# Values ahead of the value rows in self-attention, and a cross-attention pipeline of three stages instead of four

## The chip, the cores and the metric

The kernel runs on one core of one Trainium2 chip. The metric is the device time of one execution in microseconds (us). Each time below belongs to this one core. TensorE appears as PE (its matmuls) and PEld (its weight loads), VectorE as DVE, ScalarE as ACT, GpSimd as POOL, SyncE as SP.

## The reference, cut to what matters

Four models run one after the other on x (4 batches, 512 positions, 256 features) with a context of 4 x 64 x 192: a four-layer state-space stack (L0), and three transformer layers (L1, L2, L3). Each transformer layer is self-attention, cross-attention on the context, and a feed-forward part. In the kernel these three are l = 0, 1, 2. All have 16 heads; the heads of l = 0 are 16 wide, those of l = 1 and 2 are 64 wide. Of such a layer this matters:

```python
h = _layernorm(x, ln1_g, ln1_b)
x = _attention(h, h, sa_wq, sa_wk, sa_wv, sa_wo, sa_bo) + x
h = _layernorm(x, ln2_g, ln2_b)
x = _attention(h, cond_emb, ca_wq, ca_wk, ca_wv, ca_wo, ca_bo) + x
...
scores = jnp.einsum('bihd,bjhd->bhij', q, k) * scale
attn = jax.nn.softmax(scores, axis=-1)
out = jnp.einsum('bhij,bjhd->bihd', attn, v).reshape(B, S, D_ATTN)
return out @ wo + bo
```

## The kernel before, in words

Everything is float32 and stays in SBUF between the layers. The state-space stack is the first 2.5 ms; the change does not touch it. Each engine then runs its own program for the three transformer layers, and the order on an engine is exactly the order in which its program is written. The engines meet only through semaphores. A wait holds back everything behind it on the same engine.

**Self-attention** goes over 32 steps per layer, `it = 0..31` (4 batches of 8 head pairs), and each step over four query tiles `i = 0..3`, numbered `n = 4*it + i`. At each n TensorE issues `scores(n + 2)` (L1010) and `turn(n - 1)` (the transposes of the probabilities, L1020). VectorE takes the row maxima (L1402), the inverses (L1408) and copies the transposes (L1417); ScalarE does the exponentials (L1247); GpSimd scales the probabilities (L957). `values(it, 0)` at i = 3 and `values(it - 1, 1)` at i = 1 multiply the transposed probabilities by V (L1034). `project("q")` and `project("k")` (L989) at i = 0 and i = 1 make Q and K of the next tile, `value_rows` (L998) at i = 3 makes V of the tile four further on, and `finish` (L1044) is the output projection. q, k, `value_rows` and `finish` all write one PSUM bank, `B_J`. So each waits in `take` until the bank was emptied by the one before: by VectorE after q (L1394) and `finish` (L1429), by ScalarE after k (L1230) and `value_rows` (L1238). The order of these uses is in `pj_uses`. `values(it, 0)` also waits (s_at) until VectorE has taken the last output (L1424).

For l = 1 and 2 a tile is one step, so value rows and q follow each other in each step in which there are value rows (28 of 32). For l = 0 a tile is two steps (`PPT` is 2): value rows are made in the even steps up to it = 22 (12 of them), and q comes at i = 0 of the next step.

**Cross-attention** goes over steps `at`, one head pair each, as a pipeline across the engines. With it for the head pair: TensorE does `query` (L1107; each step for l = 1, 2, each second step for l = 0), `scores(it)` (L1116), `turn(it)` (four transposes, L1125), `values(it)` (L1133) and, in steps 4 and 5 of each eight, `finish` (L1142: 16 matmul instructions for l = 1, 2, and 8 for l = 0). VectorE does `shift(it)` (row maximum L1476 and subtraction L1478), `normalise(it)` (sum L1485, reciprocal L1487, multiplication L1489), the query's bias (L1465) and the residual addition `add` (L1495). ScalarE does `exps(it)` (L1293), `turned(it)` (copy of the transposes, L1299) and `output(it)` (L1308). In step `at` VectorE runs `normalise(at - 2)`, `query`, `shift(at - 1)`, in this order, before and after the change. TensorE ran `query`, `turn(at - 3)`, `scores(at - 1)`, `values(at - 4)`. `finish(b, 1)` has to wait until `add(b, 0)` has emptied PSUM bank 1.

Of the kernel before, what the change touches and what calls it, by code (L numbers as in the profile page):

```python
# [684 lines left out]
NP = HP  # L685
NITS = NB * NP
# [6 lines left out]
PPT = tuple(h // 2 for h in HPT)  # L693
# [37 lines left out]
def transformer_layers(nc, hT, IDENT, vecs, whp, wo_d, wff_d, ctx_t, ones, out):  # L731
    ctx = ExitStack()
    with ctx:
# [62 lines left out]
        def wo_of(l, c):  # L796
            return WO[:, c, 0:NTL[l] * D].rearrange("p (h m) -> p h m", h=NTL[l])
# [78 lines left out]
        with nc.Block() as block:  # L876
# [84 lines left out]
            def _(pe):  # L961
# [16 lines left out]
                def self_attention(l):  # L978
# [78 lines left out]
                    for it in range(NITS):  # L1057
                        tt = it // PPT[l]
                        first, last = it % PPT[l] == 0, it % PPT[l] == PPT[l] - 1
                        for i in range(QT):  # L1060
                            n = it * QT + i
                            if last and tt + 1 < ALLT[l] and i < 2:
                                project("qk"[i], tt + 1)
                            if n + 2 < NN:
                                scores(n + 2)
                            if n:
                                turn(n - 1)
                            if i == 1 and it:
                                values(it - 1, 1)
                            if i == 2 and it >= NP and 1 <= it % NP <= KD:  # L1070
                                finish(it // NP - 1, it % NP - 1)
                            if i == 3 and first and tt + QT < ALLT[l]:
                                value_rows(tt + QT)
                            if i == 3:
                                values(it, 0)
                    turn(NN - 1)
                    values(NITS - 1, 1)
                    for m in range(KD):
# [20 lines left out]
                def cross_attention(l):  # L1099
                    wo = wo_of(l, 1)  # L1100

                    def query(tt):
                        b, t = tt // NTL[l], tt % NTL[l]
                        pe.wait_ge(s_hn, START + (3 * l + 1) * NB + b + 1)
                        pe.wait_ge(s_cqr, START + TBASE[l] + tt)
                        for k in range(KD):
                            mm = pe.matmul(PS[:, 0, :], w_tile(l, 0, t, k), HN[:, k, b * S0:(b + 1) * S0],  # L1107
                                           start=(k == 0), stop=(k == KD - 1))
                        mm.then_inc(s_cq, 1)

                    def scores(it):
                        e, tt = l * NITS + it, it // PPT[l]
                        pe.wait_ge(s_cqr, START + TBASE[l] + tt + 1)
                        pe.wait_ge(s_cx, START + (e - 1 if it >= 2 else l * NITS))
                        for qt in range(QT):
                            mm = pe.matmul(PS[:, 2 + it % 2, qt * P:(qt + 1) * P], QC[:, tt % 2, qt * P:(qt + 1) * P],  # L1116
                                           KB[:, it % NP, it // NP, :], start=True, stop=True)
                        mm.then_inc(s_cc, 1)

                    def turn(it):  # L1120
                        e = l * NITS + it
                        pe.wait_ge(s_cp, START + e + 1)
                        pe.wait_ge(s_ctr, START + (e - 1 if it >= 2 else l * NITS))
                        for qt in range(QT):
                            mm = pe.transpose(PS[:, 4 + it % 2, qt * P:(qt + 1) * P], PB[:, it % 2, qt * P:(qt + 1) * P], IDENT[:, :])  # L1125
                        mm.then_inc(s_ct, 1)

                    def values(it):
                        e, tt = l * NITS + it, it // PPT[l]
                        pe.wait_ge(s_ctr, START + e + 1)  # L1130
                        if it % PPT[l] == 0:
                            pe.wait_ge(s_ca, START + TBASE[l] + (tt - 1 if tt >= 2 else 0))
                        pe.matmul(PS[:, 6 + tt % 2, :], VB[:, it // NP, it % NP, :], PTC[:, it % 2, :],  # L1133
                                  start=(it % PPT[l] == 0), stop=(it % PPT[l] == PPT[l] - 1)).then_inc(s_co, 1)

                    def finish(b, m):
                        i = b * KD + m
                        pe.wait_ge(s_x, START + l * XADD + NB * KD + i)
                        pe.wait_ge(s_ca, START + TBASE[l] + (b + 1) * NTL[l])
                        pe.wait_ge(s_wo[1], 64 * (l + 1))  # L1140
                        for t in range(NTL[l]):
                            mm = pe.matmul(PS[:, 1, :], wo[:, t, m * P:(m + 1) * P], ATT[:, b % 2, t, :],  # L1142
                                           start=(t == 0), stop=(t == NTL[l] - 1))
                        mm.then_inc(s_op, 1)

                    pe.wait_ge(s_rstd, START + (3 * l + 2) * NB)
                    pe.wait_ge(s_cse, START + SBASE[l + 1])
                    for at in range(NITS + 4):
                        if at < NITS and at % PPT[l] == 0:
                            query(at // PPT[l])  # L1150
                        if 0 <= at - 3 < NITS:
                            turn(at - 3)
                        if 0 <= at - 1 < NITS:
                            scores(at - 1)
                        if 0 <= at - 4:
                            values(at - 4)
                        if NP + 4 <= at < NITS and at % NP in (4, 5):
                            finish(at // NP - 1, at % NP - 4)
                    for m in range(KD):
                        finish(NB - 1, m)  # L1160

# [45 lines left out]
            def _(act):  # L1207
# [82 lines left out]
                def cross_attention(l):  # L1290
                    def exps(it):
                        act.wait_ge(s_cx, START + l * NITS + it + 1)
                        act.activation(PB[:, it % 2, :], PB[:, it % 2, :], ACT.Exp).then_inc(s_ce, 1)  # L1293

                    def turned(it):
                        e = l * NITS + it
                        act.wait_ge(s_ct, START + e + 1)
                        act.wait_ge(s_co, START + (e - 1 if it >= 2 else l * NITS))
                        act.activation(PTC[:, it % 2, :], PS[:, 4 + it % 2, :], ACT.Copy).then_inc(s_ctr, 1)  # L1299

                    def output(it):
                        tt = it // PPT[l]
                        b, t = tt // NTL[l], tt % NTL[l]
                        act.wait_ge(s_co, START + l * NITS + it + 1)
                        if b >= 2 and t == 0:
                            act.wait_ge(s_x, START + l * XADD + NB * KD + (b - 1) * KD)
                        c = V_BV + NP + t * PPT[l]
                        act.activation(ATT[:, b % 2, t, :], PS[:, 6 + tt % 2, :], ACT.Identity,  # L1308
                                       bias=VEC[:, l % 2, c:c + 1]).then_inc(s_ca, 1)
                    for at in range(NITS + 4):  # L1310
                        if 0 <= at - 3 < NITS:
                            turned(at - 3)
                        if at >= 4 and (at - 4) % PPT[l] == PPT[l] - 1:
                            output(at - 4)
                        if 0 <= at - 1 < NITS:
                            exps(at - 1)

# [32 lines left out]
            def _(dve):  # L1350
# [107 lines left out]
                def cross_attention(l):  # L1458
# [33 lines left out]
                    def add(b, m):  # L1492
                        c = V_BO + KD + m
                        dve.wait_ge(s_op, START + l * NB * KD + b * KD + m + 1)
                        dve.scalar_tensor_tensor(out=xv[:, m, b, :], in0=PS[:, 1, :], scalar=VEC[:, l % 2, c:c + 1],  # L1495
                                                 in1=xv[:, m, b, :], op0=ALU.add, op1=ALU.add).then_inc(s_x, 1)

                    for at in range(NITS + 2):
                        if at >= 2:
                            normalise(at - 2)  # L1500
                        if at < NITS and at % PPT[l] == 0:
                            query(at // PPT[l])
                        if 0 <= at - 1 < NITS:
                            shift(at - 1)
                        if NP + 5 <= at < NITS and at % NP in (5, 6):
                            add(at // NP - 1, at % NP - 5)
                    for m in range(KD):
                        add(NB - 1, m)

# [146 lines left out]
```

## Time and profile before

| | us |
|---|---|
| median of 3 runs | 5563.23 (5558.73 to 5564.69) |
| the profiled execution | 5558.73 |
| its span, from the first to the last instruction | 5556.9 |
| self-attention of l = 1, from its first projection on | 3409 to about 4056 |
| cross-attention, first to last `scores`, l = 0 | 3110.57 to 3248.86 |
| cross-attention, first to last `scores`, l = 1 | 4088.73 to 4263.57 |

The profile is of one execution. A row of the timeline shows a start, a duration, the engine, the source line, and in brackets the idle time of that engine just before it with what ended the idle time. A matmul's end is modelled, so distances are best taken from start to start.

### The profile page before, as it was taken

How to read it: one execution, taken by the hardware profiler on the slowest of the kernel's cores; microseconds unless marked ns; L12 is line 12 of the kernel's file. 1: busy time of each engine (PE TensorE's matmuls, PEld its weight loads, DVE VectorE, ACT ScalarE, POOL GpSimd, SP SyncE). 2: the span in 40 equal slices, each digit the busy share in tenths (PEclk: the TensorE clock that was granted, in tenths of full speed). 3: DMA queues.
4: the chain of work that ended last, by engine and by line, in shares of the span. 5: the costliest groups of instructions: out<-in, count | busy, mean ns of one | idle time of the engine just before them, and what ended most of it. 6: DMA issues, size and time to landing. Idle time of an engine off the chain costs nothing.

```text
span 5556.9 us, 53704 instructions
## 1 busy us (share of the span) xinstructions
PE 4975.5 (90%) x18992; PEld 2622.2 (47%) x18992; DVE 3927.1 (71%) x3924; ACT 2267.3 (41%) x3972; POOL 2552.2 (46%) x1292
## 2 busy tenths in 40 slices
PE   5888888888888888867999899999999999999999
PEld 3455554545454544433444444444444444444444
DVE  2999999999999999984667643666555155665641
ACT  3545554454555555423444323333333133333321
POOL 1555555555555555554778002666600046665000
PEclk9999999999999999998999999999999999999999
DMA  2334444344333343331000010000001000001000
GB/s 79 142 132 145 145 143 145 140 143 142 142 140 143 138 142 141 132 110 36 1 1 24 16 38 1 1 1 1 34 13 39 0 1 1 1 1 46 1 1 15
DMA packets 94439, 376.70 MB, mean 68 GB/s; under 512 B 13024, under 2 KB 14432, under 8 KB 91232
## 3 DMA queue, kind: packets, MB, share of 16 engines
q1 hardware_dynamic: 94176, 373.26, 19.0%
q8 instruction: 157, 2.57, 0.2%
q14 instruction: 106, 0.87, 0.1%
HBM read 369.94 MB, written 3.28 MB: 67 GB/s over the span
## 4 chain that ended last, share of the span: by engine, by line
PE 44%; DVE 6%; POOL 2%; issue 1%; ACT 1%; DMA 0%; SPq 0%; DVEq 0%; ACTq 0%
PE PS L1010 6%; PE PS L1020 6%; PE PS L1034 6%; PE PS L989 5%; PE PS L1176 5%; PE PS L1185 3%; PE PS L998 3%; PE PS L1044 3%; PE PS L1142 2%; POOL PA L957 2%; PE PS L968 1%; DVE PA L1478 1%; DVE CST L1485 1%; DVE CST L1476 1%; PE PS L975 1%
## 5 line engine op out<-in xcount | busy, mean ns | idle before, releaser
L561 POOL TENSOR_TENSOR UH<-UH,BC 128x1152 f32<-128x1152 f32 x512 | 1343.5, 2624 | 1123.2 <-DVE U L620 1123.2
L957 POOL TENSOR_SCALAR PA<-PA,INV 128x512 f32<-128x512 f32 x768 | 1190.6, 1566 | 1177.6 <-DVE INV L1408 1177.6
L357 PE MATMUL Y<-UH,ident_sb 128*128 128x512 f32 (+1 forms) x3072 | 1175.4, 526 | 270.5 <-POOL UH L561 215.3
L628 DVE TENSOR_TENSOR_SCAN UH<-DA,U 128x1152 f32<-128x1152 f32 x512 | 1307.2, 2553 | 21.2 <-ACT DA L507 3.8
L357 PEld LDWEIGHTS Y<-UH,ident_sb 128*128 128x128 f32 x3072 | 591.1, 203 | 894.6 <-issue 568.0
L1247 ACT ACTIVATE PA<-PS,NMX 128x512 f32<-128x512 f32 x768 | 521.0, 683 | 1019.1 <-DVE NMX L1402 1006.7
L507 ACT ACTIVATE DA<-DT,NEGA 128x575 f32<-128x575 f32 x1024 | 722.9, 764 | 485.1 <-DVEq L612 261.0
L620 DVE TENSOR_TENSOR U<-DTX,BC 128x1152 f32<-128x1152 f32 x512 | 701.5, 1370 | 60.3 <-DVE stream L642 8.0
L1402 DVE TENSOR_REDUCE NMX<-PS 128x2 f32<-128x1024 f32 x384 | 468.1, 1220 | 296.8 <-PE PS L1010 296.8
L1417 DVE COPY VP<-PS 128x512 f32<-128x512 f32 x768 | 491.9, 681 | 15.2 <-PE PS L1020 14.7
L1020 PEld LDWEIGHTS PS<-ident_sb,PA 128*128 128x128 f32 x3072 | 329.4, 142 | 317.3 <-issue 176.2
L1020 PE MATMUL PS<-ident_sb,PA 128*128 128x128 f32 x3072 | 438.4, 282 | 9.6 <-POOL PA L957 8.7
L1010 PE MATMUL PS<-QK 64*128 64x512 f32 (+1 forms) x1536 | 435.9, 645 | 4.7 <-issue 2.5
L1034 PE MATMUL PS<-VP 128*64 128x256 f32 (+1 forms) x3072 | 373.3, 385 | 2.7 <-DVE VP L1417 2.5
L989 PE MATMUL PS<-HN,W 128*128 128x512 f32 x640 | 309.8, 606 | 5.1 <-DVEq L1397 2.9
L313 PE MATMUL PAIR<-HN,WA 128*128 128x288 f32 x1024 | 279.8, 417 | 20.9 <-DVE HN L588 6.2
L1176 PE MATMUL PS<-HN,VP 128*128 128x512 f32 x640 | 288.6, 592 | 4.5 <-issue 4.5
L1034 PEld LDWEIGHTS PS<-VP 128*64 128x64 f32 (+1 forms) x3072 | 191.9, 128 | 168.4 <-issue 57.6
L313 PE MATMUL PAIR<-XPAD,DG 128*128 128x288 f32 x1024 | 259.7, 406 | 3.3 <-ACTq L457 1.8
L1394 DVE TENSOR_SCALAR QK<-PS,VEC 128x512 f32<-128x512 f32 x80 | 64.8, 810 | 273.4 <-PE PS L989 273.4
L1519 DVE SCALAR_TENSOR_TENSOR QK<-PS,VEC,QK 128x512 f32<-128x512 f32 x64 | 48.1, 751 | 250.2 <-ACT QK L1326 250.2
L313 PEld LDWEIGHTS PAIR<-HN,WA 128*128 128x128 f32 x1024 | 189.1, 195 | 73.0 <-ACTq L452 7.3
(124 smaller groups left out, 5176.4 us busy)
## 6 DMA issues: line engine op xcount, KB each, us to landing
BC<-bc_rows SPq DMA_DIRECT2D x512, 576.0 KB, 3.7
WA<-mamba_a SPq DMA_DIRECT2D x16, 1421.0 KB, 7.5
W<-pair_w SPq DMA_DIRECT2D x6, 3072.0 KB, 10.5
WB<-mamba_b SPq DMA_DIRECT2D x16, 514.0 KB, 5.0
VP<-ff_w SPq DMA_DIRECT2D x2, 3072.0 KB
WO<-out_w SPq DMA_DIRECT2D x4, 1024.0 KB
stream<-x_t SPq DMA_DIRECT2D x2, 1024.0 KB, 6.7
VP<-ff_w SPq DMA_DIRECT2D x2, 1024.0 KB
```

Of the source, the lines that this page charges most:

```text
L313: mm = pe.matmul(PAIR[0:out_rows, a, 0:HT], lhs, rhs(a), start=start, stop=stop)
L357: mm = pe.matmul(Y[:, a:b], IDENT[:, :], UH[:, SLOT[j], a:b], start=(s == 0), stop=(s == DS - 1), skip_group_check=True)
L507: ins = act.activation(DA[:, j % NDA, c * T + 1:(c + 1) * T], DT[:, bass.ds(par * (KI * T) + cc * T + 1, T - 1)], ACT.Exp, scale=NEGA[:, b ...
L561: pool.tensor_tensor(h, h, BC[:, j % NBB, 1, :].unsqueeze(1).broadcast_to([P, HK, T]), ALU.mult).then_inc(s_hc, 1)
L620: dve.tensor_tensor(u, x, BC[:, j % NBB, 0, :].unsqueeze(1).broadcast_to([P, HK, T]), ALU.mult).then_inc(s_u, 1)
L628: dve.tensor_tensor_scan(UH[:, SLOT[j], :], DA[:, j % NDA, :], U[:, 0:HC], 0.0, ALU.mult, ALU.add).then_inc(s_scan, 1)
L957: pool.tensor_scalar(PR[:, n % 3, j, :], PR[:, n % 3, j, :], INV[:, n % 4, j:j + 1], None, ALU.mult).then_inc(s_ps, 1)
L989: mm = pe.matmul(PS[:, B_J, :], w_tile(l, "qk".index(kind), t, k), HN[:, k, b * S0:(b + 1) * S0], start=(k == 0), stop=(k == KD - 1))
L1010: mm = pe.matmul(PS[:, B_S + 2 * (n % 2) + j, :], Q[r:r + HW[l], tt % 2, qt * P:(qt + 1) * P], K[r:r + HW[l], tt % 2, :], start=True, stop ...
L1020: mm = pe.transpose(PS[:, B_T + j, kt * P:(kt + 1) * P], PR[:, n % 3, j, kt * P:(kt + 1) * P], IDENT[:, :])
L1034: mm = pe.matmul(PS[r:r + HW[l], B_V, half * 256:(half + 1) * 256], VT[:, tt // QT % 2, kt, c:c + HW[l]], PT[:, hh % 2, kt, j, :], start=( ...
L1176: mm = pe.matmul(PS[:, 2 * (f % 2) + g, :], w1[:, k, c:c + P], HN[:, k, b * S0:(b + 1) * S0], start=(k == 0), stop=(k == KD - 1))
```

## The change

In self-attention, at i = 3, TensorE issues `values(it, 0)` ahead of `value_rows(tt + QT)` instead of behind it. In cross-attention the distance between stages is cut: `turn` runs two steps behind the step counter instead of three and `values` three instead of four, and within a step TensorE's order becomes `query`, `values`, `turn`, `scores`. ScalarE's `turned` and `output` and the output projection with its addition move one step earlier, and the loop has 35 steps instead of 36.

```diff
@@ self_attention, TensorE
                             if i == 1 and it:
                                 values(it - 1, 1)
+                            if i == 3:
+                                values(it, 0)
                             if i == 2 and it >= NP and 1 <= it % NP <= KD:
                                 finish(it // NP - 1, it % NP - 1)
                             if i == 3 and first and tt + QT < ALLT[l]:
                                 value_rows(tt + QT)
-                            if i == 3:
-                                values(it, 0)
@@ cross_attention, TensorE
-                    for at in range(NITS + 4):
+                    for at in range(NITS + 3):
                         if at < NITS and at % PPT[l] == 0:
                             query(at // PPT[l])
-                        if 0 <= at - 3 < NITS:
-                            turn(at - 3)
+                        if 0 <= at - 3:
+                            values(at - 3)
+                        if 0 <= at - 2 < NITS:
+                            turn(at - 2)
                         if 0 <= at - 1 < NITS:
                             scores(at - 1)
-                        if 0 <= at - 4:
-                            values(at - 4)
-                        if NP + 4 <= at < NITS and at % NP in (4, 5):
-                            finish(at // NP - 1, at % NP - 4)
+                        if NP + 3 <= at < NITS and at % NP in (3, 4):
+                            finish(at // NP - 1, at % NP - 3)
@@ cross_attention, ScalarE
-                    for at in range(NITS + 4):
-                        if 0 <= at - 3 < NITS:
-                            turned(at - 3)
-                        if at >= 4 and (at - 4) % PPT[l] == PPT[l] - 1:
-                            output(at - 4)
+                    for at in range(NITS + 3):
+                        if at >= 3 and (at - 3) % PPT[l] == PPT[l] - 1:
+                            output(at - 3)
+                        if 0 <= at - 2 < NITS:
+                            turned(at - 2)
                         if 0 <= at - 1 < NITS:
                             exps(at - 1)
@@ cross_attention, VectorE
-                        if NP + 5 <= at < NITS and at % NP in (5, 6):
-                            add(at // NP - 1, at % NP - 5)
+                        if NP + 4 <= at < NITS and at % NP in (4, 5):
+                            add(at // NP - 1, at % NP - 4)
```

## Rows read from the trace of the kernel before

**Rows 1.** The page: busy time, share of the span, instructions.

```profile
PE 4975.5 (90%) x18992; PEld 2622.2 (47%) x18992; DVE 3927.1 (71%) x3924; ACT 2267.3 (41%) x3972; POOL 2552.2 (46%) x1292
```

**Rows 2.** Busy time by stretch, self-attention l = 1: us, PE, PEld, DVE, ACT, POOL, clock.

```profile
3409.00:4056.00 647.00, 635.77 (x3118) 310.71 (x3118) 379.16 (x601) 234.53 (x594) 397.04 (x256) 1.00 0.03 11
```

**Rows 3.** Timeline, self-attention l = 1, i = 3 with value rows, then without.

```profile
3954.36 1.23 PE L1020 MATMUL PS<-ident_sb,PA 128*128 128x128 f32 x8
...
3955.43 1.88 PE L998 MATMUL PS<-W,HN 128*128 128x512 f32 x4
...
3957.24 1.95 PE L1034 MATMUL PS<-VP 128*64 128x256 f32 x16
...
3958.04 0.59 ACT L1238 ACTIVATE VP<-PS 128x512 f32<-128x512 f32 x1
3959.12 1.98 PE L989 MATMUL PS<-HN,W 128*128 128x512 f32 x4
...
3971.94 1.23 PE L1020 MATMUL PS<-ident_sb,PA 128*128 128x128 f32 x8
...
3973.20 1.95 PE L1034 MATMUL PS<-VP 128*64 128x256 f32 x16
```

**Rows 4.** Timeline, start of self-attention l = 0: value rows, then q at once.

```profile
2559.60 1.98 PE L998 MATMUL PS<-W,HN 128*128 128x512 f32 x4 [0.73 <-ACTq L1240]
...
2562.32 1.98 PE L989 MATMUL PS<-HN,W 128*128 128x512 f32 x4 [0.73 <-ACTq L1240]
```

**Rows 5.** Timeline, cross-attention l = 1, one regular step.

```profile
4174.47 0.68 DVE L1476 TENSOR_REDUCE CST<-PS 128x8 f32<-128x512 f32 x1
...
4176.49 0.60 PE L1125 MATMUL PS<-ident_sb,PA 128*128 128x128 f32 x4
...
4176.93 1.06 PE L1116 MATMUL PS<-KB,PA 128*128 128x128 f32 x8
...
4177.53 0.69 DVE L1489 TENSOR_TENSOR PA<-PA,CST 128x512 f32<-128x512 f32 x1
...
4178.86 0.68 DVE L1476 TENSOR_REDUCE CST<-PS 128x8 f32<-128x512 f32 x1
```

**Rows 6.** Timeline, cross-attention l = 0: first scores; last turn and last scores.

```profile
3110.57 1.35 PE L1116 MATMUL PS<-KB,PA 128*128 128x128 f32 x8 [2.18 <-DVE PA L1465]
...
3248.36 0.66 PE L1125 MATMUL PS<-ident_sb,PA 128*128 128x128 f32 x4 [0.81 <-DVE PA L1489]
3248.86 1.06 PE L1116 MATMUL PS<-KB,PA 128*128 128x128 f32 x8
```

**Rows 7.** Timeline, cross-attention l = 1: first scores, a step with finish, the end.

```profile
4088.73 1.92 PE L1116 MATMUL PS<-KB,PA 128*128 128x128 f32 x8
...
4196.48 1.06 PE L1116 MATMUL PS<-KB,PA 128*128 128x128 f32 x8
...
4197.58 0.69 DVE L1476 TENSOR_REDUCE CST<-PS 128x8 f32<-128x512 f32 x1 [0.52 <-PE PS L1116]
...
4199.71 7.13 PE L1142 MATMUL PS<-ATT,WO 128*128 128x512 f32 x16 [1.31 <-DVE stream L1495]
...
4206.68 1.88 PE L1107 MATMUL PS<-HN,W 128*128 128x512 f32 x4
...
4263.57 1.06 PE L1116 MATMUL PS<-KB,PA 128*128 128x128 f32 x8
...
4269.70 0.69 DVE L1489 TENSOR_TENSOR PA<-PA,CST 128x512 f32<-128x512 f32 x1
4270.45 0.66 PE L1125 MATMUL PS<-ident_sb,PA 128*128 128x128 f32 x4 [2.16 <-DVE PA L1489]
...
4273.74 7.11 PE L1142 MATMUL PS<-ATT,WO 128*128 128x512 f32 x16 [0.82 <-issue]
```

**Rows 8.** Cross-attention l = 0: a finish, and the clock (seventh number) meanwhile.

```profile
3162.49 5.40 PE L1142 MATMUL PS<-ATT,WO 128*128 128x512 f32 x8 [2.02 <-DVE stream L1495]
...
3163.00:3164.00 1.00, 1.00 (x2) 0.33 (x1) 0.93 (x3) 0.00 (x0) 0.00 (x0) 0.50 0.00 0
```

## The prediction

> **What bounds the kernel now.** I read the page first: TensorE is busy 90% of the span, VectorE 71% [rows 1]. Such a share is a mean over stages, so next the busy time by stretch, for the two stages that the change touches. In self-attention TensorE is busy 635.77 of 647 us and everybody else far less [rows 2]: its order of instructions is the path, and any wait put into it lengthens the stage. Then the timeline of single steps, to see which wait ends last, and there the two stages differ.
>
> In self-attention TensorE runs turn, value rows, values, q without a hole: starts at 3954.36, 3955.43, 3957.24, 3959.12 [rows 3]. The reader is to see what lies under the values: they start 1.81 us after the value rows and run 1.88 us to the start of q, and meanwhile ScalarE empties the shared bank (its copy starts at 3958.04), so q finds it free. Where nothing lies between, at the start of the stage, q starts 2.72 us after the value rows, 0.73 of it idle, released by ScalarE's program [rows 4].
>
> In cross-attention of l = 1 a regular step takes 4.39 us (row maximum at 4174.47, the next at 4178.86). VectorE's row sets it: maximum, subtraction, wait for the exponential, sum, reciprocal, multiplication, query bias. Turn and scores (4176.49, 4176.93) belong to other head pairs than the one VectorE normalises at 4177.53 [rows 5]. That is what the distance of three steps buys: VectorE never waits for TensorE in a regular step. For l = 0, with a query only in each second step, 31 steps take 138.29 us (3110.57 to 3248.86), 4.46 each with the `finish` steps among them [rows 6].
>
> **Part 1, self-attention.** Nothing is added or removed; two neighbours swap. The values now start where tail steps, which have no value rows, start them: 1.26 us after the turn (3971.94 to 3973.20) instead of the 1.07 that the value rows take (3954.36 to 3955.43) [rows 3]. The 0.19 is the wait for the last output, in VectorE's queue behind the copies; value rows covered it. Values run 1.88, then value rows, and q comes 2.72 behind them [rows 4] since its cover is gone. From turn to q: 1.26 + 1.88 + 2.72 = 5.86 against 3959.12 - 3954.36 = 4.76, so 1.10 more. ScalarE's exponentials are done by then (its copy started 3958.04 with them ahead of it [rows 3]; new value rows end after 3959), so they add nothing. Where `finish` stood at i = 2, or in step 0, the output is long taken and the 0.19 falls away: 0.91.
>
> Behind q on TensorE stand the scores, for which the maxima, exponentials and GpSimd wait; in the timeline each of them is idle at that point, so they slide along and absorb nothing. Count: l = 1 and 2 have 28 value rows, 21 x 1.10 + 7 x 0.91 = 29.5 each; l = 0 has 12, 9 x 1.10 + 3 x 0.91 = 12.6. Sum 71.6. Bounds: 68 x 0.73 = 50 (only the idle of [rows 4]) and 68 x 1.10 = 75. I take 71, the start-to-start sum. Something earlier in return? The halves of the probabilities' buffer come free 1.8 us sooner, but VectorE's copies wait for the turn, not for that buffer, so zero.
>
> **Part 2, cross-attention.** Now `turn(at - 2)` stands ahead of `scores(at - 1)` on TensorE and needs `normalise(at - 2)` of the same step; VectorE's `shift(at - 1)` needs these scores; the next normalisation needs that shift. That is one ring through all engines: scores to maximum 1.10 (4196.48 to 4197.58) [rows 7]; maximum to multiplication 3.06 (4174.47 to 4177.53, exponential within) [rows 5]; multiplication to turn 0.75 (4269.70 to 4270.45) [rows 7]; turn to scores 0.50 (3248.36 to 3248.86) [rows 6]. Sum 5.41 us per step, against 4.39 and, for l = 0, less than 4.46. TensorE's query and values come ahead of the turn and fit under the ring: 16 instructions on 512 columns took 6.97 from start to start of what follows, restart included [rows 7], so 0.43 each; four and two make 2.6, and 4.91 - 0.9 = 4.0 is there (scores hold TensorE 0.9: 1.06 less the overlap with what follows). VectorE's query bias runs under turn and scores. ScalarE's `output` and `turned` end before its next exponential is due (the shift has yet to come), so that reorder costs nothing; without this cover it would be at most one copy per step, 0.59 us by the like one in [rows 3].
>
> Steps with `finish`, three pairs per layer. First of a pair: scores 0.90, 16 x 0.43 = 6.86, query 1.72, values 0.86, turn 0.43: 10.77; for l = 0 (8 instructions) 7.34. Second: it waits for `add`, 3.23 after the scores start (4196.48 to 4199.71), then 6.97 to the query (4206.68) [rows 7], 1.72, 0.86, 0.43: 13.21; for l = 0, with no query in that step, 3.23 + 3.44 + 0.86 + 0.43 = 7.96. The first interval is longer by its slow scores, 1.92 instead of 1.06 [rows 7] and, for l = 0, 1.35 [rows 6]: 6.27 and 5.70.
>
> l = 1 and 2: 6.27 + 24 x 5.41 + 3 x (10.77 + 13.21) = 208.05, before 4263.57 - 4088.73 = 174.84 [rows 7]: +33.2. The end is shorter: last scores to last finish took 10.17 (4263.57 to 4273.74); now 1.10 + 3.06 + 0.75 and 3.29 from turn to finish (4270.45 to 4273.74) = 8.20: -2.0. So +31.2 each. l = 0: 5.70 + 24 x 5.41 + 3 x (7.34 + 7.96) = 181.44, before 138.29: +43.2, less 2.0: +41.2. Together +103.6. Bounds: -6 (the shorter ends alone, if the ring is no ring) and +103.6 plus 96 x 0.59 = 160 (ScalarE's reorder uncovered).
>
> **The clock.** In steps of l = 0 without a query TensorE now waits from about 1.8 to 4.9 us after the scores start, 3.1 us, twelve times; before the second `finish` of each pair about 2.3 us, nine times. In the trace a wait of 2.02 us before such a `finish` was followed by granted clock 0.50, the 1.2 GHz level, and its 8 instructions took 5.40 us instead of 8 x 0.43 = 3.44: 1.9 lost [rows 8]. Elsewhere a wait as long passed without a fall (2.16 us before the last turn of l = 1 [rows 7]). Zero falls is one bound, 21 x 1.9 = 40 the other; I take half, +20. The Trainium skill (TensorE: Matmul & The Clock Gate, Loop structure matters more than you think) says: "Whether your matmuls stay warm is determined by your loop nest". By it the new waits could bring the low clock throughout; the trace agrees at one `finish` and not at the last turn.
>
> **Sum.** 71 + 104 + 20 = +195 on the profiled execution's 5558.73 (span 5556.9), which gives 5754; that execution was 4.5 below the median of its three runs, so 5758. DMA: SP's loads wait for projections and values, which come later by as much as their stage is stretched; each next load has a cross-attention stage of 175 us or more to hide in, so zero.
>
> **Rivals.**
> - Part 1 hidden: ScalarE releases the bank faster in mid-stage than at its start. For: only the start of the stage shows the hand-over bare. Against: the copy cannot start before the value rows end, and the 0.73 stood before each of four projections in a row. Only +124: 5687.
> - Part 2 hidden: TensorE gets the turn sooner because VectorE waits less. Against: every link of the ring is a measured distance. Only part 1: +71: 5634.
> - The clock falls in regular steps of all layers (72 steps more at 1.9 us, +137): 5895. Against: for l = 1 and 2 the wait left in a regular step is 1.4 us, and the wait of 1.31 before `finish` passed at full clock (its instructions at 0.43) [rows 7].
> - Faster: VectorE's wait for the exponential, an estimated 0.59 us (a ScalarE instruction of that shape [rows 3]) in each of 93 steps, goes away, since less stands ahead of it on ScalarE (`turned` of an older pair no more), and the ends are 6 us shorter: -61, 5502. It decides only if turn and scores are ready within VectorE's present 4.39 us, that is if the ring were shorter by 1.02; and in [rows 5] the exponential depends on the subtraction alone.
> - Nothing measurable: both waits fall into idle time of a path elsewhere. Against: 635.77 of 647 busy [rows 2].
>
> **How the numbers follow.** Forecast 80%; part 1 hidden 6, part 2 hidden 5, low clock throughout 4, faster 2, nothing 2, other 1. A difference of under 0.2% (11 us) is what a measurement of this kernel can't tell from none. Low end: 50 + 98 and no clock fall gives 5711, taken to 5700 toward the first rival; high end: the clock's bound 40 instead of 20 gives 5778, taken to 5800. Outside lie the rivals, about 18 in 100. Faster 0.02, same 0.02, slower 0.96.
>
> **What would show it.** In the changed profile: q's L989 in steps with value rows with about 0.7 us idle released by ScalarE's program; its starts 2.72 after L998; row maxima L1476 5.4 us apart in all three layers, each with an idle of over 1 us released by L1116; turn L1125 always released by L1489; the last scores of l = 1 about 208 us after the first; self-attention of l = 1 29 to 30 us longer; low clock stretches in cross-attention of l = 0. Wrong if L1476 keeps its 4.39 us, or q follows value rows without a hole, or the clock falls in l = 1.

## The result and the profile after

| | before | after |
|---|---|---|
| median, us | 5563.47 (4 runs, 5558.73 to 5564.69) | 5767.15 (4 runs, 5765.01 to 5771.17) |
| ratio to before | | 1.0368, 95% interval 1.0352 to 1.0385 |
| the profiled execution, us | 5558.73 | 5772.53 |
| its span, us | 5556.9 | 5770.7 |

The change makes the kernel 3.7% slower. The prediction was 5758 (5700 to 5800). Each trace below is of one execution: for the kernel before it is the shortest on record (5558.73), for the change the longest (5772.53). So the spans differ by 213.8 us, the medians by 203.7. The first thing to read is the page's line of busy times, which answers to [rows 1]:

```profile
PE 5049.1 (87%) x18992; PEld 2658.1 (46%) x18992; DVE 3934.4 (68%) x3924; ACT 2275.0 (39%) x3972; POOL 2549.6 (44%) x1292
```

The instruction counts are those of before. The span is 213.8 us longer, and PE is busy 73.6 us longer although it does the same instructions: about two thirds of the loss is waiting (140 us), one third is matmuls that take longer. (The value rows of self-attention are busy 6.7 us longer in all, 1.99 us instead of 1.88 in rows like those below, though the clock is full there; so not all of the 73.6 is clock.) The groups by line say who waits, for the q and k projections, the transposes and the output projection of cross-attention:

```profile
L989 PE MATMUL PS<-HN,W 128*128 128x512 f32 x640 | 309.8, 606 | 54.9 <-ACTq L1240 52.0 <-DVEq L1397 2.9
L1142 PE MATMUL PS<-ATT,WO 128*128 128x512 f32 x320 | 164.9, 672 | 24.5 <-DVE stream L1495 22.0 <-issue 2.5
L1125 PE MATMUL PS<-ident_sb,PA 128*128 128x128 f32 x384 | 66.3, 298 | 121.7 <-DVE PA L1489 121.6
```

and in the kernel before:

```profile
L989 PE MATMUL PS<-HN,W 128*128 128x512 f32 x640 | 309.8, 606 | 5.1 <-DVEq L1397 2.9 <-ACTq L1240 2.2
L1142 PE MATMUL PS<-ATT,WO 128*128 128x512 f32 x320 | 144.4, 602 | 18.9 <-DVE stream L1495 16.4 <-issue 2.5
L1125 PE MATMUL PS<-ident_sb,PA 128*128 128x128 f32 x384 | 59.0, 276 | 20.6 <-DVE PA L1489 20.6
```

The last numbers are the idle time before the group and what ended it. The projections now wait 49.8 us more, for ScalarE's program; the transposes wait 101.1 us more, for VectorE's multiplication. The output projection waits only 5.6 us more but is busy 20.5 us longer at the same 320 instructions: it runs partly at a lower clock.

**Self-attention.** Busy time by stretch (us, PE, PEld, DVE, ACT, POOL, clock, DMA share, GB/s) for l = 1, which answers to [rows 2]:

```profile
3500.00:4115.00 615.00, 591.97 (x2938) 291.70 (x2936) 358.35 (x566) 220.92 (x565) 385.47 (x249) 1.00 0.02 6
```

PE is now busy 591.97 of 615 us, where it was 635.77 of 647. The timeline of i = 3 with value rows, which answers to [rows 3]:

```profile
4058.62 1.23 PE L1020 MATMUL PS<-ident_sb,PA 128*128 128x128 f32 x8
4059.88 1.95 PE L1034 MATMUL PS<-VP 128*64 128x256 f32 x16
4061.76 1.99 PE L998 MATMUL PS<-W,HN 128*128 128x512 f32 x4
4064.48 1.98 PE L989 MATMUL PS<-HN,W 128*128 128x512 f32 x4 [0.73 <-ACTq L1240]
```

Turn to q is 4064.48 - 4058.62 = 5.86 us, where it was 4.76 [rows 3]; q sits idle 0.73 behind the value rows, as at the start of the stage [rows 4]. Behind a `finish` the output is long taken, and turn to values is 1.02 instead of 1.26:

```profile
4014.88 1.09 PE L1020 MATMUL PS<-ident_sb,PA 128*128 128x128 f32 x8
4015.90 1.95 PE L1034 MATMUL PS<-VP 128*64 128x256 f32 x16
```

From first to last `scores` (L1010) the stage takes 498.9 us for l = 0 (486.1 before) and 613.5 for l = 1 and for l = 2 (583.5 before in both): +12.8, +30.0, +30.0. The granted clock stays at 1.00 in the stretch of l = 1 above.

**Cross-attention.** A regular step of l = 1 in the timeline, which answers to [rows 5]:

```profile
4209.23 0.66 PE L1125 MATMUL PS<-ident_sb,PA 128*128 128x128 f32 x4 [1.28 <-DVE PA L1489]
...
4209.73 1.06 PE L1116 MATMUL PS<-KB,PA 128*128 128x128 f32 x8
...
4210.82 0.69 DVE L1476 TENSOR_REDUCE CST<-PS 128x8 f32<-128x512 f32 x1 [0.92 <-PE PS L1116]
...
4213.89 0.69 DVE L1489 TENSOR_TENSOR PA<-PA,CST 128x512 f32<-128x512 f32 x1
...
4214.64 0.66 PE L1125 MATMUL PS<-ident_sb,PA 128*128 128x128 f32 x4 [1.28 <-DVE PA L1489]
...
4215.13 1.06 PE L1116 MATMUL PS<-KB,PA 128*128 128x128 f32 x8
```

Here the ring can be read off: scores to maximum 1.09, maximum to multiplication 3.07, multiplication to turn 0.75, turn to scores 0.49, together 5.40. PE and VectorE now wait for each other in every step. First to last `scores`, against [rows 6, 7]: l = 0 194.23 us (138.29 before), l = 1 212.53 (174.84), l = 2 211.72 (174.85).

The steps with `finish` and the drain are where the clock comes in. A drain here is the end of a stage, in which the last head pair goes through the engines with nothing behind it. The second `finish` of a pair in l = 1 and the end of that layer in the timeline, which answer to [rows 7]:

```profile
4258.34 1.06 PE L1116 MATMUL PS<-KB,PA 128*128 128x128 f32 x8
4261.56 8.83 PE L1142 MATMUL PS<-ATT,WO 128*128 128x512 f32 x16 [2.17 <-DVE stream L1495]
4270.23 1.88 PE L1107 MATMUL PS<-HN,W 128*128 128x512 f32 x4
...
4406.04 1.91 PE L1116 MATMUL PS<-KB,PA 128*128 128x128 f32 x8
...
4411.81 1.11 PE L1125 MATMUL PS<-ident_sb,PA 128*128 128x128 f32 x4 [2.69 <-DVE PA L1489]
...
4413.61 2.08 PE L1133 MATMUL PS<-PA,VB 128*128 128x512 f32 x2 [0.69 <-ACT PA L1299]
4416.51 9.88 PE L1142 MATMUL PS<-ATT,WO 128*128 128x512 f32 x16 [0.82 <-issue]
```

and the clock (seventh number) at the start of that `finish`, as in [rows 8]:

```profile
4262.00:4265.00 3.00, 3.00 (x4) 1.01 (x3) 1.12 (x3) 0.00 (x0) 0.00 (x0) 0.50 0.00 0
```

After a wait of 2.17 us the granted clock is at 0.50, the 1.2 GHz level, from early in the `finish` on, and the `finish` takes 8.83 us instead of 7.13. In the drain TensorE's work from the last scores to the last `finish` runs at least partly at that level: the scores take 1.91 instead of 1.06, the transposes 1.11 instead of 0.66, the last `finish` 9.88 instead of 7.11.

### The profile page after: what moved, and what is told of

Read it like the earlier page. It is cut to its first block, busy times and chain, and to the rows that moved or that the text cites. A ratio compares the mean times of both kernels' runs of the same rounds, so it can differ in the third digit from the quotient of the medians.

```text
span 5770.7 us, 53704 instructions
## 1 busy us (share of the span) xinstructions
PE 5049.1 (87%) x18992; PEld 2658.1 (46%) x18992; DVE 3934.4 (68%) x3924; ACT 2275.0 (39%) x3972; POOL 2549.6 (44%) x1292
## 3 DMA queue, kind: packets, MB, share of 16 engines
q8 instruction: 157, 2.57, 0.2%
## 4 chain that ended last, share of the span: by engine, by line
PE 45%; DVE 6%; POOL 2%; ACT 2%; issue 1%; DMA 0%; SPq 0%; ACTq 0%; DVEq 0%
PE PS L1010 6%; PE PS L1020 6%; PE PS L1034 6%; PE PS L989 5%; PE PS L1176 5%; PE PS L1185 3%; PE PS L1142 3%; PE PS L998 3%; PE PS L1044 2%; POOL PA L957 2%; PE PS L1116 2%; PE PS L1125 1%; DVE CST L1476 1%; DVE PA L1478 1%; PE PS L968 1%; DVE PA L1489 1%
## 5 line engine op out<-in xcount | busy, mean ns | idle before, releaser
L1010 PE MATMUL PS<-QK 64*128 64x512 f32 (+1 forms) x1536 | 435.4, 644 | 4.8 <-issue 2.5
L989 PE MATMUL PS<-HN,W 128*128 128x512 f32 x640 | 309.8, 606 | 54.9 <-ACTq L1240 52.0
```

The source lines that it names most:

```text
L989: mm = pe.matmul(PS[:, B_J, :], w_tile(l, "qk".index(kind), t, k), HN[:, k, b * S0:(b + 1) * S0], start=(k == 0), stop=(k == KD - 1))
L1010: mm = pe.matmul(PS[:, B_S + 2 * (n % 2) + j, :], Q[r:r + HW[l], tt % 2, qt * P:(qt + 1) * P], K[r:r + HW[l], tt % 2, :], start=True, stop ...
```

## The experiments

Each time is a median, with a ratio and its 95% interval against the kernel before on the same chip (5563.23 for the first four, 5563.05 for the last three).

**Part 1 alone.** Cross-attention as before; the change is only this:

```diff
+                            if i == 3:
+                                values(it, 0)
                             if i == 2 and it >= NP and 1 <= it % NP <= KD:
                                 finish(it // NP - 1, it % NP - 1)
                             if i == 3 and first and tt + QT < ALLT[l]:
                                 value_rows(tt + QT)
-                            if i == 3:
-                                values(it, 0)
```

> Only part 1: in self-attention values ahead of value rows; cross-attention as before. Theory (q has lost its cover): +71 to +75 us on 5563.5, so about 5637; q's L989 in the 68 steps with value rows idle 0.73 us each, starts 2.72 us behind L998. Rival (in the full change the cost sits in cross-attention alone and the swap is hidden): within 10 us of 5563.5.

Measured 5635.75 us, ratio 1.0130 (1.0116 to 1.0144): +72.5. Self-attention of l = 2 takes 613.5 us; first to last `scores` of its cross-attention is 174.0 (174.8 in l = 1), as before within 1 us. Part 1 costs what the count said, and it is not hidden.

**Part 2 alone.** Self-attention as before, cross-attention as in the change.

```diff
@@ self_attention, TensorE, against the change
-                            if i == 3:
-                                values(it, 0)
                             if i == 2 and it >= NP and 1 <= it % NP <= KD:
                                 finish(it // NP - 1, it % NP - 1)
                             if i == 3 and first and tt + QT < ALLT[l]:
                                 value_rows(tt + QT)
+                            if i == 3:
+                                values(it, 0)
```

> Only part 2: cross-attention with the shorter distances and turn ahead of scores; self-attention as before. Theory: the two parts add up, 5767 - 73 = 5694, with row maxima L1476 5.41 us apart in regular steps of all three layers and the same falls of the clock as in the full change, give or take. Rival (the parts share a cost, such as the clock): under 5680 or over 5710.

Measured 5695.3, ratio 1.0237 (1.0224 to 1.0251): +132.1. Self-attention of l = 1 and 2 takes its 583.5 us, first to last `scores` of cross-attention 212.7 in l = 2. The two parts add up: 72.5 + 132.1 = 204.6 against 203.7 for both.

**Is it the ring?** Part 2 alone, with the three-stage distance, but PE issues `scores(at - 1)` ahead of `turn(at - 2)`. The turn still waits for `normalise(at - 2)`, but the scores no longer stand behind it.

```diff
@@ cross_attention, TensorE, against part 2 alone
-                        if 0 <= at - 2 < NITS:
-                            turn(at - 2)
                         if 0 <= at - 1 < NITS:
                             scores(at - 1)
+                        if 0 <= at - 2 < NITS:
+                            turn(at - 2)
```

> As the cross-only kernel, three stages, but within a step TensorE issues scores(at-1) ahead of turn(at-2). Theory (the cost is the ring turn, scores, shift, normalise, which this opens): back to 4.39 us a step for l = 1 and 2, and 5563 +- 5 us in all. Rival (the shorter distance itself costs, since the turn comes one step after its scores): steps stay above 5 us, 5650 or more.

Measured 5574.38, ratio 1.0021 (1.0012 to 1.0029): of 132 us, 121 are gone. The regular step of l = 1:

```profile
4113.39 1.05 PE L1116 MATMUL PS<-KB,PA 128*128 128x128 f32 x8
...
4114.31 0.66 PE L1125 MATMUL PS<-ident_sb,PA 128*128 128x128 f32 x4
...
4114.89 0.68 DVE L1476 TENSOR_REDUCE CST<-PS 128x8 f32<-128x512 f32 x1
```

The turn follows the scores with no idle time, and neither does the row maximum wait; scores come each 4.39 us again, as before. So the loss lay in the order of two neighbours on PE at this distance, not in the distance of three stages as such. The 11 us over were not expected. In the profiled execution (5563.94, the fastest of the 11) the two finish intervals and the two behind them take 32.0 us in l = 1 (10.86 + 12.77 + 3.91 + 4.47) and 31.1 in the kernel before (10.77 + 12.35 + 3.91 + 4.05); for l = 0, 23.2 and 21.35. With three such groups in each layer that is 0.9 x 6 + 1.9 x 3 = 11 us lost on `finish`. But the runs of this kernel reach from 5563.94 to 5583.22, with mean clocks of 0.962 to 0.957, while 15 runs of the kernel before, taken with them, lie within 3 us, and the fastest one has these losses too. How much of the 11 us above is `finish` and how much clock isn't settled.

**What the clock costs, first attempt.** The whole change, and in each step of l = 0 without a query three extra multiplications of two instructions each, ahead of the turn's wait, into the bank that the turn then overwrites. They leave the result as it is.

```diff
@@ cross_attention, TensorE, turn(it), against the change
-                        pe.wait_ge(s_cp, START + e + 1)
                         pe.wait_ge(s_ctr, START + (e - 1 if it >= 2 else l * NITS))
+                        for r in range(3 if PPT[l] == 2 and it % 2 == 1 else 0):
+                            pe.matmul(PS[:, 4 + it % 2, :], ONES[:, :], HN[:, 0, 0:512], start=True, stop=True)
+                        pe.wait_ge(s_cp, START + e + 1)
```

> The full change, and for l = 0, in each step without a query, three extra matmuls of 512 columns (6 instructions at 0.43, 2.6 us) into the bank that the turn is about to overwrite, in the place where TensorE only waited for the normalisation; results unchanged. Theory (the 12.8 us by which first to last scores of l = 0 exceed the ring's 181.4 are the low clock): these 12.8 us go, some 2 to 4 at the end of the stage too, 5750 to 5755. Rival (the excess is another wait, or work in that gap lengthens the ring): 5767 or more.

Measured 5765.16, ratio 1.0365 (1.0349 to 1.0381): 2 us less than the change, where 12 to 17 were expected. First l = 0 by stretch in the change and here (PE's busy time is the second number, the clock the seventh):

```profile
3126.00:3345.00 219.00, 160.70 (x579) 90.72 (x580) 113.36 (x188) 49.67 (x80) 6.96 (x2) 0.86 0.05 20
```

```profile
3127.00:3345.00 218.00, 184.84 (x678) 100.22 (x679) 115.17 (x189) 53.37 (x84) 6.96 (x2) 0.97 0.06 25
```

The clock rose from 0.86 to 0.97, and the regular steps of l = 0, up to 6.27 us in the change, are 5.41 and 5.47 from the third on, but for the last (5.88). Then the timeline at a second `finish` of l = 0:

```profile
3189.88 5.40 PE L1144 MATMUL PS<-ATT,WO 128*128 128x512 f32 x8 [2.17 <-DVE stream L1497]
3195.12 1.02 PE L1135 MATMUL PS<-PA,VB 128*128 128x512 f32 x2
3195.98 2.74 PE L1124 MATMUL PS<-HN,ONES 128*128 128x512 f32 x6
3198.55 0.60 PE L1127 MATMUL PS<-ident_sb,PA 128*128 128x128 f32 x4
```

Behind the second `finish` of a pair PE doesn't wait at all, so there the extra instructions (L1124) stood on the path, 3198.55 - 3195.98 = 2.57 us three times; and the fall at the `finish` itself (5.40 for 8 instructions) stayed in two of the three; over all layers 6 of 9 second finishes fell here, 8 of 9 in the change. The edit had a second cost: with the turn's two waits in the other order a regular step of l = 1 and 2 takes 5.47 us instead of 5.41, in some 50 steps 3 us. Without 7.7 and 3 it would, by this count, have been at 5754, where it was expected.

**Second attempt.** No extra instructions in those three steps, and two of the same kind (four instructions) in the wait ahead of each second `finish`, in all layers.

```diff
@@ cross_attention, TensorE, against the first attempt
-                        for r in range(3 if PPT[l] == 2 and it % 2 == 1 else 0):
+                        for r in range(3 if PPT[l] == 2 and it % 2 == 1 and not (it > NP and it % NP == 3) else 0):
...
+                        if NP + 3 <= at < NITS and at % NP == 4:
+                            for r in range(2):
+                                pe.matmul(PS[:, 4 + (at - 1) % 2, :], ONES[:, :], HN[:, 0, 0:512], start=True, stop=True)
                         if NP + 3 <= at < NITS and at % NP in (3, 4):
                             finish(at // NP - 1, at % NP - 3)
```

> The full change with matmuls that only fill waits, results unchanged: the three of the earlier kernel (l = 0, steps without a query, now not in the steps with a finish, where they stood on the path at 2.57 us each), and in all layers two of 512 columns (1.72 us) in the wait before the second finish of each pair. Theory (the clock falls in these waits and costs 1.7 to 1.8 us at eight of nine finishes and some 7 us in the other steps of l = 0): intervals of scores with the second finish back to 13.2 and 8.0 us, in all 15 to 22 us less than 5767, so 5745 to 5752. Rival (the long finishes are no matter of the clock): 5767 or more.

Measured 5748.39, ratio 1.0333 (1.0317 to 1.0349), 18.8 us less than the change. The same `finish` in l = 1:

```profile
4246.19 1.06 PE L1116 MATMUL PS<-KB,PA 128*128 128x128 f32 x8
4247.09 1.88 PE L1161 MATMUL PS<-HN,ONES 128*128 128x512 f32 x4
4249.42 7.13 PE L1144 MATMUL PS<-ATT,WO 128*128 128x512 f32 x16 [0.45 <-DVE stream L1500]
4256.39 1.88 PE L1107 MATMUL PS<-HN,W 128*128 128x512 f32 x4
```

It starts 3.23 us after the scores, as in the change, so nothing is delayed; only the idle time is filled, and the 16 instructions take 7.13 us instead of 8.83. None of the nine second finishes falls. This interval is 13.21 us, the predicted one, where it was 14.9; in l = 0 it is 8.06 instead of 9.75, and first to last `scores` of l = 0 takes 183.76 instead of 194.23. More instructions in less time: what was missing was the clock. Between first and last `scores` the three layers take 10.5, 3.1 and 2.2 us less than in the change, although their regular steps carry the 0.06 of the first attempt. In the drains of l = 1 and 2 nothing was added. In l = 0 the last turn is one of those with extra instructions, so this drain shows what the clock costs there:

```profile
3312.60 2.74 PE L1124 MATMUL PS<-HN,ONES 128*128 128x512 f32 x6
...
3315.44 0.66 PE L1127 MATMUL PS<-ident_sb,PA 128*128 128x128 f32 x4
...
3318.74 3.67 PE L1144 MATMUL PS<-ATT,WO 128*128 128x512 f32 x8 [0.82 <-issue]
```

Behind the extra instructions the granted clock is 1.00. Turn to `finish` takes 3.30 us and the `finish` 3.67; in the change they take 4.70 and 5.97 in this place, at 0.50.

**Can the hand-over of the bank be covered again?** Part 1 alone, with PE's scores moved between the value rows and q (and VectorE's row maximum ahead of the q copy to match), so that q finds the bank empty.

```diff
@@ self_attention, TensorE, against part 1 alone
-                            if last and tt + 1 < ALLT[l] and i < 2:
-                                project("qk"[i], tt + 1)
+                            if last and tt + 1 < ALLT[l] and i == 1:
+                                project("k", tt + 1)
                             if n + 2 < NN:
                                 scores(n + 2)
+                            if last and tt + 1 < ALLT[l] and i == 0:
+                                project("q", tt + 1)
@@ self_attention, VectorE
-                            if last and tt + 1 < ALLT[l] and i == 0:
-                                query(tt + 1)
...
                             if n + 2 < NN:
                                 shift(n + 2)
+                            if last and tt + 1 < ALLT[l] and i == 0:
+                                query(tt + 1)
```

> Part 1 alone, and at i = 0 TensorE issues scores(n + 2) ahead of project q (VectorE takes the maxima ahead of the q copy, to match). Theory (the 73 us of part 1 are 0.91 of missing cover and 0.19 of waiting for the last output): the scores, 1.06 us, are a new cover between value rows and q, so q's idle of 0.73 goes in all 68 steps, and about 51 x 0.19 = 10 us are left: 5565 to 5580. Rival (the loss is in the order of values and value rows itself, for example value rows that come too late for their readers): 5625 or more.

Measured 5600.87, ratio 1.0067 (1.0053 to 1.0081): 35 of the 73 us come back, fewer than expected. The timeline:

```profile
3503.06 1.22 PE L1020 MATMUL PS<-ident_sb,PA 128*128 128x128 f32 x8
3504.31 1.95 PE L1034 MATMUL PS<-VP 128*64 128x256 f32 x16
3506.19 1.98 PE L998 MATMUL PS<-W,HN 128*128 128x512 f32 x4
3508.11 1.13 PE L1010 MATMUL PS<-QK 64*128 64x512 f32 x4
3509.16 1.98 PE L989 MATMUL PS<-HN,W 128*128 128x512 f32 x4
3510.99 1.04 PE L1020 MATMUL PS<-ident_sb,PA 128*128 128x128 f32 x8
...
3511.19 0.81 DVE L1396 TENSOR_SCALAR QK<-PS,VEC 128x512 f32<-128x512 f32 x1 [0.68 <-PE PS L989]
...
3512.11 1.98 PE L989 MATMUL PS<-HN,W 128*128 128x512 f32 x4
3514.03 1.13 PE L1010 MATMUL PS<-QK 64*128 64x512 f32 x4
```

and turn and k in the kernel before:

```profile
3962.09 1.09 PE L1020 MATMUL PS<-ident_sb,PA 128*128 128x128 f32 x8
3963.02 1.88 PE L989 MATMUL PS<-HN,W 128*128 128x512 f32 x4
```

The idle time ahead of q is gone (scores at 3508.11, q at 3509.16). But the bank has one more hand-over a little later: VectorE's copy of q runs from 3511.19 to 3512.00, and k, the next user, starts at 3512.11, 1.12 us behind the turn; before, it was 3963.02 - 3962.09 = 0.93 in the same place. From the turn of i = 3 to the scores behind k it is 10.97 us here (3503.06 to 3514.03), 10.47 before and 11.57 in the change. So the wait moved to the next user and became smaller. Of the 0.50 that is left, this accounts for 0.19. Another 0.18 is the wait for the last output, which was expected to stay (turn to values 1.25 us, where turn to value rows was 1.07). The rest is spacing: value rows and k each take 1.92 to the scores behind them instead of 1.81.

**A better version.** The kernel before, with its four stages and its self-attention; PE's scores ahead of its turn, and VectorE's normalisation at the end of its step, so that it isn't due until the exponential is done.

```diff
@@ cross_attention, TensorE, against the kernel before
+                        if 0 <= at - 1 < NITS:
+                            scores(at - 1)
                         if 0 <= at - 3 < NITS:
                             turn(at - 3)
-                        if 0 <= at - 1 < NITS:
-                            scores(at - 1)
@@ cross_attention, VectorE
-                        if at >= 2:
-                            normalise(at - 2)
                         if at < NITS and at % PPT[l] == 0:
                             query(at // PPT[l])
                         if 0 <= at - 1 < NITS:
                             shift(at - 1)
                         if NP + 5 <= at < NITS and at % NP in (5, 6):
                             add(at // NP - 1, at % NP - 5)
+                        if at >= 2:
+                            normalise(at - 2)
```

> The kernel before with its four-stage cross-attention, reordered the other way: TensorE issues scores(at-1) ahead of turn(at-3), and VectorE runs query, shift(at-1), add, and then normalise(at-2), so that it no longer stands waiting for the exponential (0.66 us a step). Theory (what sets a step is the longest ring or row, not the number of stages): VectorE's row falls from 4.39 to about 3.8, TensorE's own 3.9 to 4.0 takes over; about 19 steps x 0.4 for each of l = 1 and 2 and 0.25 x 25 for l = 0, so 5540 to 5548. Rival (another wait takes its place, such as the turn before the shift): 5560 or more.

Measured 5544.24, ratio 0.9968 (0.9955 to 0.9980): 18.8 us faster than the kernel before. A regular step of l = 1:

```profile
4166.28 1.05 PE L1116 MATMUL PS<-KB,PA 128*128 128x128 f32 x8
...
4167.17 0.60 PE L1125 MATMUL PS<-ident_sb,PA 128*128 128x128 f32 x4
...
4167.88 0.69 DVE L1476 TENSOR_REDUCE CST<-PS 128x8 f32<-128x512 f32 x1 [0.21 <-PE PS L1125]
...
4169.21 0.67 DVE L1485 TENSOR_REDUCE CST<-PA 128x8 f32<-128x512 f32 x1
...
4170.19 1.05 PE L1116 MATMUL PS<-KB,PA 128*128 128x128 f32 x8
```

The step is 3.91 us instead of 4.39: the sum (L1485) has no idle time ahead of it, while in the kernel before VectorE sat 16.7 us in 24 steps of this layer, 0.70 each, waiting for the exponential there. First to last `scores` of l = 1 takes 165.4 us instead of 174.84. For l = 0 it gives nothing (139.38 against 138.29, and 1.7 of the latter is a fall of the clock [rows 8]): pairs of steps take 7.69 us instead of 8.07, but the steps around `finish` take that back (8.98, 2.19, 6.16 behind the first `finish` interval, against 9.63, 2.19, 3.91). The two reorderings were not run one by one, so which of them brings how much is not shown.

## Why the prediction came out as it did

**What bounds the kernel:** held. In self-attention the order on PE sets the time, and the wait put into it came out in full. In cross-attention VectorE's row of 4.39 us set the step before; now the ring through both engines does.

**Part 1, +71.6:** held. The spans give 12.8 + 30.0 + 30.0 = 72.8, the kernel with this part alone 72.5; the 0.73 idle and the 5.86 from turn to q are in the rows, and behind a `finish` it is 0.24 less (0.19 predicted). The rival "part 1 hidden" falls by the same row. The lower bound of 50 is the idle time alone, and that stands in the groups (49.8 more ahead of L989); the other third is start-to-start distance that no idle column shows: the output wait and the loss of overlap at each restart.

**Part 2, the ring, +103.6:** the mechanism and the step time held: 5.40 measured, 5.41 predicted, each link within 0.01. (The idle time before the row maximum is 0.92 in such a step, where the prediction looked for over 1, and the first interval of l = 1, put at 6.27 for slow scores, took 5.41.) The first `finish` of a pair takes 10.77 or 10.78 in l = 1 and 7.34 in l = 0 with the clock kept, as predicted. The kernel with scores ahead of the turn shows that it is this ring and not another: with the link from turn to scores open, the step goes back to 4.39. "Part 2 hidden" fell with it.

**The ends, -2.0 in each layer:** wrong, as part of the same sum. From the last scores to the last `finish` it is 4416.51 - 4406.04 = 10.47 us, 8.20 predicted, 10.17 before. The chain of 8.20 was put together from durations at full clock, and the drain of the changed kernel doesn't run at it (last scores 1.91 instead of 1.06, turn 1.11 instead of 0.66, the last two instructions of values 2.08). Where the extra instructions kept the clock up behind the slow scores of l = 0, turn to `finish` took the predicted 3.3 us. The shorter pipeline saves its links and the clock takes them back.

**The clock, +20:** this term was mis-sized; it came to about 36 in the profiled execution. The prediction also named a fall of the clock in l = 1 as a sign of being wrong, and that sign came: all three second finishes of l = 1 and its drain fell. The prediction took half of 21 falls at 1.9 us. What is above the sums of the ring: l = 0 194.23 - 181.44 = 12.8; l = 1 212.53 - 208.05 = 4.5; l = 2 3.7; together 21. That is the 20 of the forecast, but by luck and not for its reasons: of the nine second finishes eight fell, each 1.65 to 1.80 (13.8 together), so not half of them but nearly all; the twelve waits of some 2.9 us in l = 0 cost 7.4 together, 0.6 each (0 to 0.9 in a regular interval, 1.2 in two of the three first `finish` intervals). In the kernel with part 2 alone 6 of 9 second finishes fell, and the waits of l = 0 cost 12.3, so these counts differ from one execution to the next. What was left out altogether are the drains: 2.3 for each way to the last `finish` (6.8), and the last `finish` itself, 9.88 instead of 7.11 twice and 5.97 instead of 3.67 once (7.9). 21 + 6.8 + 7.9 = 36. The kernel that fills the waits takes back 15.8 of the 21 in these stretches, 19 with the 3 us that its own edit costs. Of the drains it tests one: in l = 0 it takes back 1.4 from turn to `finish` and 2.3 in the last `finish`. In l = 1 and 2, where nothing fills the drain, the last `finish` still takes 9.75 and 9.62 us, and that this is clock is read from durations beside a granted clock of 0.50. The "low clock throughout" rival didn't come: in regular steps of l = 1 and 2, with waits of 1.28 us, the clock stayed up: the first ten intervals of l = 1 are all 5.40 or 5.41.

By the rule of the Trainium skill that the prediction quotes (TensorE: Matmul & The Clock Gate, Loop structure matters more than you think) the loop nest decides whether the matmuls keep the clock. This case's traces agree: with another order in the loop body, second finishes with a fall went from 1 to 8 of 9.

**The sum.** 72.8 + 103.6 + 36 = 212.4 of the 213.8 by which the spans differ. The difference is within what the start shows: the first scores of l = 0 come at 2570.6 instead of 2568.1, 2.5 us later, before any moved instruction has run. In the other kernels they come at 2565.6 to 2570.3, which doesn't follow the edits. The forecast added 195, so against the profiled execution (5754 forecast, 5772.53 measured) it is 18.8 short, nearly all of it clock. That 5758 stands only 9 from the median of 5767 is owed in part to the medians lying 10 closer to each other than the two traced executions; which term is smaller in the executions without a trace is not known.

**The range.** Its low end was taken from 50 + 98. The 98 stands there without its working; 103.6 less the 6 of the shorter ends would give it, and these 6 are already in the 103.6. The wider bounds of part 2, -6 and 160, were not carried into the range. It held because part 1 and the ring, the two large terms, were right within 2 us.

## What to carry to other kernels

When the distance between stages of a software pipeline is cut, write down for each engine what now stands ahead of what, and look for a closed chain: if A's instruction waits for B's result of the same step and B's next work stands behind that instruction on A, the step can't be shorter than the sum of all links, whatever else is free. Here the cure was the order of two neighbours and not the distance. And when a change puts new waits ahead of dense matmul work, price the clock for each of them, the drains at the end of a stage too.

## What the runs showed of the hardware that was not expected

- The longer wait was not the dearer one: 2.17 us ahead of a second `finish` was followed by the 1.2 GHz level in 8 of 9 cases of the changed kernel, each 1.65 to 1.80 us dear; the waits of 2.94 us in l = 0 cost 0.6 us each on the mean (1.0 in the kernel with part 2 alone).
- Whether the clock fell at a second `finish` went with the wait ahead of it, but not strictly: 20 of 27 fell behind 2.17 us (the change, part 2 alone, the first attempt), 4 of 9 behind 2.02 us (l = 0 of the kernel before, of part 1 alone and of the one with q behind the scores), none of 9 behind 1.73 us (scores ahead of the three-stage turn), none of 18 behind 1.30 us (l = 1 and 2 of the same three as for 2.02).
- Idle time filled with four matmul instructions whose result nobody reads (1.88 us of 2.17) kept the clock at all nine second finishes: 7.13 us instead of 8.83 for 16 instructions.
- A PSUM bank that changes hands through another engine costs PE more than the idle time shown: value rows to q 2.72 us from start to start with 0.73 idle, against 1.81 from value rows to values where nothing waits.
- The kernel with scores ahead of the three-stage turn scattered over 19 us in 11 runs, with mean clocks of 0.957 to 0.962, where 15 runs of the kernel before stay within 3 us. The cause is open.
